# DLRM tower on one core: two PSUM banks for the pair sums, shared banks for the projection, the folds and the first MLP layer

## What was changed

`sum_ps` gets a second bank, and step `k` (and the small matmuls of slot `k`) uses bank `k % 2`; `relu0` is doubled with it. `wide_ps` goes away: the projection writes bank 0 of `outer_ps`, the folds write banks 0 and 1, and the first MLP layer banks 2 and 3, so that the outer rounds wait for what read those banks. The transpose for the first MLP layer now takes the dense columns with it (`z_cat` holds 64 columns of every group, loaded by one DMA) and writes the 64 rows twice, to both halves of the partitions. The first MLP layer then uses row tiles of 64 partitions by turns. Projection, its turning, second fold, first reduce and second spread move to other slots, and ScalarE does the Relu of the first MLP layer ahead of the copies of turned embeddings in its slot.

```diff
...
-PROJ, Z0_FIN, TURN_P, Z0_DIAG, Z0_SUM = 10, 9, 11, 9, 10
-Z_BUILD = (11, 15)
+PROJ, Z0_FIN, TURN_P, Z0_DIAG, Z0_SUM = 11, 9, 13, 9, 10
+Z_BUILD = (11, 16)
 ROUNDS = (12, 16)
-FOLD = (14, 19)
-REDUCE = (15, 20)
+FOLD = (14, 18)
+REDUCE = (16, 20)
 Z_T, HIDDEN1, HIDDEN2, OUTPUT = 21, 23, (25, 28), 31
 LAST_SLOT = PER * (GROUPS - 1) + OUTPUT
 
...
 SIDE_ORDER = sorted([(PER * g + at, what, g) for g in range(GROUPS) for what, at in
                      (("z0", Z0_SUM), ("z_t", Z_T), ("h2a", HIDDEN2[0]), ("h2b", HIDDEN2[1]), ("y", OUTPUT))])
 SIDE_AT = {s: (what, g) for s, what, g in SIDE_ORDER}
+CAT = 3 * F + DENSE
+PROJ_BANK, FOLD_BANK, H1_BANK = 0, (0, 1), 2
 
 
 def group_at(slot, offset):
...
-        relu0 = sb("relu0", [P, PAIR, PAIRS - F])
+        relu0 = sb("relu0", [P, 2, PAIR, PAIRS - F])
...
-        z_cat = sb("z_cat", [P, CAT_RING, 3 * F])
+        z_cat = sb("z_cat", [P, GROUPS, CAT])
...
-        h0 = sb("h0", [3 * F + DENSE, BATCH])
-        w1_sb = sb("w1_sb", [3 * F + DENSE, HID1])
+        h0 = sb("h0", [P, 2, P])
+        w1_sb = sb("w1_sb", [2 * CAT, HID1])
...
         turn_ps = ps("turn_ps", [P, 2, PAIR * E])
-        sum_ps = ps("sum_ps", [P, 512])
+        sum_ps = ps("sum_ps", [P, 2, 512])
         outer_ps = ps("outer_ps", [P, J, 512])
-        wide_ps = ps("wide_ps", [P, 512])
-        z0_ps = sum_ps[:, SUM_COLS:SUM_COLS + F]
-        z_t_ps = sum_ps[0:3 * F, SUM_COLS + F:SUM_COLS + F + P]
-        h2_ps = sum_ps[:, SUM_COLS + F:SUM_COLS + F + P]
-        y_ps = sum_ps[0:1, SUM_COLS + F:SUM_COLS + F + P]
+        SIDE = slice(SUM_COLS + F, SUM_COLS + F + P)
 
...
         def wait_side(eng, slot):
 
-            before = [(kind, n) for at, kind, n in SIDE_ORDER if at <= slot]
-            if before:
-                kind, n = before[-1]
+            earlier = [(kind, n) for at, kind, n in SIDE_ORDER if at <= slot and (slot - at) % 2 == 0]
+            if earlier:
+                kind, n = earlier[-1]
                 done, count = {"z0": (z0_taken, n + 1), "z_t": (h0_ready, n + 1), "h2a": (h2_ready, H2 * n + 1),
                                "h2b": (h2_ready, H2 * n + 2), "y": (y_ready, n + 1)}[kind]
                 eng.wait_ge(done, count)
@@ -238,7 +223,7 @@
             sp.dma_start(sample_sb[:], sample_mask).then_inc(later_in, 16)
             sp.dma_start(fold_sb[:], fold_sel).then_inc(later_in, 16)
             sp.wait_ge(gathered[2], PAIR * 16)
-            sp.dma_start(h0[3 * F:, :], dense_t).then_inc(top_in, 16)
+            sp.dma_start(z_cat[:, :, 3 * F:], dense_b).then_inc(top_in, 16)
             sp.dma_start(w1_sb[:], w_top1).then_inc(top_in, 16)
...
                 if g >= PT_RING:
                     dve.wait_ge(outer_done, ROUND_NO[1, g - PT_RING, TURNS - 1] + 1)
                 nc.vector.transpose(proj_b[:, g % PT_RING, :].rearrange("p (f m) -> p f m", f=F),
-                                    wide_ps[:].rearrange("p (s f) -> p f s", f=F)).then_inc(proj_ready, 1)
+                                    outer_ps[:, PROJ_BANK, :].rearrange("p (s f) -> p f s", f=F)).then_inc(proj_ready, 1)
 
             def reduce_fields(k, g):
 
                 dve.wait_ge(fold_done[k], g + 1)
-                nc.vector.tensor_reduce(z_cat[:, g % CAT_RING, (k + 1) * F:(k + 2) * F],
-                                        wide_ps[:, 0:F * F].rearrange("p (f o) -> p o f", o=F),
+                nc.vector.tensor_reduce(z_cat[:, g, (k + 1) * F:(k + 2) * F],
+                                        outer_ps[:, FOLD_BANK[k], 0:F * F].rearrange("p (f o) -> p o f", o=F),
                                         AX.X, ALU.add).then_inc(z_ready[k], 1)
 
...
                     for t in range(PAIR):
-                        nc.scalar.activation(relu0[:, t, :], sum_ps[:, t * PAIRS + F:(t + 1) * PAIRS], ACT.Relu, bias=bias_sb[:, 0:1],
+                        nc.scalar.activation(relu0[:, k % 2, t, :], sum_ps[:, k % 2, t * PAIRS + F:(t + 1) * PAIRS], ACT.Relu, bias=bias_sb[:, 0:1],
                                              accum_out=pair_sum[:, g % 2, PAIR * i + t:PAIR * i + t + 1]).then_inc(relu0_ready, 1)
-                    own = sum_ps[:, 0:SUM_COLS].rearrange("p (t k) -> p t k", k=PAIRS)[:, :, 0:F]
+                    own = sum_ps[:, k % 2, 0:SUM_COLS].rearrange("p (t k) -> p t k", k=PAIRS)[:, :, 0:F]
                     nc.scalar.activation(own0[:, g % 2, PAIR * i:PAIR * (i + 1), :], own, ACT.Relu,
                                          bias=bias_sb[:, 0:1]).then_inc(relu0_ready, 1)
 
@@ -431,31 +416,32 @@
                 nc.scalar.activation(relu_k[:, k, q, :, :, :].rearrange("p j h n -> p (j h n)"),
                                      outer_ps[:].rearrange("p j n -> p (j n)"), ACT.Relu).then_inc(outer_relu, 1)
 
-            def take_side(what, g):
+            def take_side(slot, what, g):
 
                 if what == "z0":
                     act.wait_ge(z0_done, g + 1)
-                    at_least(act, z_t_done, g - CAT_RING + 1)
-                    nc.scalar.copy(z_cat[:, g % CAT_RING, 0:F], z0_ps).then_inc(z0_taken, 1)
+                    nc.scalar.copy(z_cat[:, g, 0:F], sum_ps[:, slot % 2, SUM_COLS:SUM_COLS + F]).then_inc(z0_taken, 1)
                 elif what == "z_t":
                     act.wait_ge(z_t_done, g + 1)
-                    nc.scalar.copy(h0[0:3 * F, g * P:(g + 1) * P], z_t_ps).then_inc(h0_ready, 1)
+                    at_least(act, h1_done, g - 1)
+                    nc.scalar.copy(h0[:, g % 2, :], sum_ps[:, slot % 2, SIDE]).then_inc(h0_ready, 1)
...
             def relu_hidden1(g):
 
                 act.wait_ge(h1_done, g + 1)
                 at_least(act, h2_done, H2 * g)
                 for i in range(H1):
-                    nc.scalar.activation(h1[:, i * P:(i + 1) * P], wide_ps[:, i * P:(i + 1) * P], ACT.Relu,
+                    src = outer_ps[:, H1_BANK + i % 2, i // 2 * P:(i // 2 + 1) * P]
+                    nc.scalar.activation(h1[:, i * P:(i + 1) * P], src, ACT.Relu,
                                          bias=b_cols[:, i:i + 1]).then_inc(h1_ready, 1)
 
...
                 if slot - 1 in ROUND_AT:
                     relu_round(*ROUND_AT[slot - 1])
-                take_turned(slot + 2)
                 if (g := group_at(slot - 1, HIDDEN1)) is not None:
                     relu_hidden1(g)
+                take_turned(slot + 2)
                 relu_pairs(slot)
                 if slot in SIDE_AT:
-                    take_side(*SIDE_AT[slot])
+                    take_side(slot, *SIDE_AT[slot])
                 squares(slot + 2)
 
         @block.tensor
@@ -485,7 +471,7 @@
 
             def wait_sums_read(slot):
 
-                at_least(pe, relu0_ready, 3 * min(slot, STEPS))
+                at_least(pe, relu0_ready, 3 * min(slot - 1, STEPS - (slot - STEPS) % 2))
 
             def turn(k):
 
@@ -494,8 +480,8 @@
                         wait_gathered(k)
                     at_least(pe, prods_dve, k - 1)
                     for i in range(PAIR * EC):
-                        if i == 2 and k - 3 in SIDE_AT:
-                            wait_side(pe, k - 3)
+                        if i == 2 and k - 4 in SIDE_AT:
+                            wait_side(pe, k - 4)
                         if i == 3:
                             wait_sums_read(k - 2)
                         last = nc.tensor.transpose(turn_ps[:, k % 2, i * P:(i + 1) * P], emb[:, k % EMB_RING, i * P:(i + 1) * P],
@@ -507,7 +493,7 @@
                 if k < STEPS:
                     if k >= STEPS - 2:
                         pe.wait_ge(prods_dve, k + 1)
-                        wait_side(pe, k - 1)
+                        wait_side(pe, k - 2)
                         wait_sums_read(k)
                     pe.wait_ge(prods_other[k % PRODS_RING], N_OTHER * (k // PRODS_RING + 1))
                     x = prods[:, k % PRODS_RING, :].rearrange("p (t c r k) -> p c r t k", t=PAIR, c=EC, r=ROWS)
@@ -516,9 +502,9 @@
                             for s in range(ROWS // 2):
                                 if (c, odd, s) == (1, 1, 2):
                                     wait_gathered(k + 3)
-                                if (c, odd, s) == (1, 1, 3) and k in WIDE_AT:
-                                    wait_wide(pe, *WIDE_AT[k])
-                                last = nc.tensor.matmul(sum_ps[s * 2 * F:(s + 1) * 2 * F, 0:SUM_COLS], w_sb[:, c, odd, :],
+                                if (c, odd, s) == (1, 1, 3) and (g := group_at(k, PROJ)) is not None and g > 0:
+                                    pe.wait_ge(outer_relu, ROUND_NO[1, g - 1, TURNS - 1] + 1)
+                                last = nc.tensor.matmul(sum_ps[s * 2 * F:(s + 1) * 2 * F, k % 2, 0:SUM_COLS], w_sb[:, c, odd, :],
                                                         x[:, c, 2 * s + odd, :, :], start=c == 0 and odd == 0,
                                                         stop=c == EC - 1 and odd == 1)
                     last.then_inc(sums_done, 1)
@@ -527,34 +513,44 @@
 
```

(75 more changed lines are left out.)

## The program it belongs to

```python
e = jnp.stack([tbl_0[ids[:, 0]], ..., tbl_15[ids[:, 15]]], axis=1)      # [2048, 16, 256]
for i in range(3):
    z = jnp.einsum('bfe,bge->bfge', x, xk).reshape(B, F * F, E)         # x = e, xk = e at first
    z = jnp.einsum('bcl,oc->bol', jnp.swapaxes(z, 1, 2), Ws[i]) + bs[i][None, :, None]
    z = jnp.sum(jax.nn.relu(z), axis=-1)
    outs.append(z)
    xk = jnp.broadcast_to(z[:, :, None], (B, F, E))
h = jnp.concatenate([z_of_all_layers, dense_ctx], axis=1)               # [2048, 64]
h = jnp.maximum(h @ W_top1 + b_top1, 0.0)                               # 512
h = jnp.maximum(h @ W_top2 + b_top2, 0.0)                               # 256
y = h @ W_top3
```

## Baseline

| what | value |
| --- | --- |
| time, median of 3 runs | 614.34 us (613.95 to 615.65) |
| the profiled execution | 614.28 us, span 612.5 us |
| TensorE (PE) busy | 566.3 us, 92% of the span |
| VectorE (DVE) busy | 494.5 us, 81%; of this the 128 products of L222 462.2 us, 3646 ns each |
| GpSimd (POOL) busy | 463.1 us, 76% |
| ScalarE (ACT) busy | 437.6 us, 71% |
| mean granted TensorE clock | 0.989 of full speed |
| chain that ended last | PE 68%, DVE 20%, issue 7%, ACT 3%, POOL 2% |

### Profiler output for the unedited kernel

How to read it: one execution, slowest core, us unless ns; L and a number is a source line. 1 busy time by engine, 2 the same in 40 slices (tenths; PEclk the granted TensorE clock), 3 DMA queues, 4 the chain that set the end, 5 groups by cost and what they waited for, 6 DMA issues and landing times.

```text
span 612.5 us, 18145 instructions
## 1 busy us (share of the span) xinstructions
PE 566.3 (92%) x7680; PEld 329.1 (54%) x7680; DVE 494.5 (81%) x220; ACT 437.6 (71%) x1234; POOL 463.1 (76%) x565
## 2 busy tenths in 40 slices
PE   1778889999999999999999999999999999999776
PEld 1334445555555565655556555555556565555444
DVE  5898899888888988888889888888899888887100
ACT  2466677768778776878878777887877786886542
POOL 5989888888878887888878888888878788862000
PEclk9999899999999999999999999999999999999978
DMA  4422222222222222222222122222222222210000
GB/s 98 115 76 73 62 62 71 61 62 63 61 62 63 61 63 63 61 63 61 63 63 65 58 64 62 60 63 61 63 64 63 68 61 59 59 45 1 1 1 2
DMA packets 14788, 35.89 MB, mean 59 GB/s; under 512 B 5921, under 2 KB 6305, under 8 KB 14689
## 3 DMA queue, kind: packets, MB, share of 16 engines
q0 software_dynamic: 12288, 33.57, 19.3%
q1 hardware_dynamic: 2418, 1.16, 0.8%
HBM read 34.70 MB, written 0.01 MB: 57 GB/s over the span
## 4 chain that ended last, share of the span: by engine, by line
PE 68%; DVE 20%; issue 7%; ACT 3%; POOL 2%; DMA 0%; SPq 0%; DVEq 0%; POOLq 0%; ACTq 0%
PE sum_ps L521 29%; DVE prods L222 19%; PE turn_ps L501 9%; PE outer_ps L564 9%; PE wide_ps L585 7%; PE sum_ps L541 5%; PE wide_ps L576 4%; PE outer_ps L559 3%; ACT relu_k L431 2%; POOL emb L262 2%; PE sum_ps L536 1%; PE wide_ps L593 1%; PE sum_ps L547 0%; PE sum_ps L533 0%; DMA id_lim<-id_limits 0%
## 5 line engine op out<-in xcount | busy, mean ns | idle before, releaser
L222 DVE TENSOR_TENSOR prods<-turn_ps,emb_t 128x3360 f32<-128x3360 f32 x128 | 462.2, 3646 | 11.8 <-ACT emb_t L404 8.9
L262 POOL DMA_INDIRECT emb<-tables,rows_sb x256 | 252.1, 985 | 44.9 <-issue 31.1
L521 PE MATMUL sum_ps<-prods,w_sb 128*32 128x272 f32 x4096 | 267.1, 400 | 2.5 <-POOL prods L222 2.3
L521 PEld LDWEIGHTS sum_ps<-prods,w_sb 128*32 128x32 f32 x4096 | 126.0, 110 | 94.0 <-issue 14.5
L421 ACT ACTIVATE relu<-sum_ps,bias_sb 128x120 f32<-128x120 f32 x256 | 91.8, 370 | 100.8 <-PE sum_ps L521 96.6
L272 POOL TENSOR_TENSOR prods<-emb_t 128x256 f32<-128x256 f32 x128 | 94.8, 741 | 53.8 <-ACT emb_t L404 50.3
L431 ACT ACTIVATE relu_k<-outer_ps 128x2048 f32<-128x2048 f32 x64 | 120.9, 1889 | 4.5 <-PE outer_ps L564 4.4
L501 PE MATMUL turn_ps<-ident_sb,emb 128*128 128x128 f32 x512 | 90.7, 295 | 29.7 <-DVE prods L222 10.9
L403 ACT COPY emb_t<-turn_ps 128x512 f32<-128x512 f32 x128 | 76.1, 595 | 44.2 <-PE turn_ps L501 36.2
L501 PEld LDWEIGHTS turn_ps<-ident_sb,emb 128*128 128x128 f32 x512 | 55.1, 143 | 88.8 <-issue 49.0
L411 ACT ACTIVATE prods<-emb_t 128x512 f32<-128x512 f32 x128 | 83.0, 649 | 0.1
(11 more groups left out here) (41 smaller groups left out, 269.2 us busy)
## 6 DMA issues: line engine op xcount, KB each, us to landing
emb<-tables,rows_sb POOLq DMA_INDIRECT x256
w_sb<-w_top SPq DMA_DIRECT2D x1, 512.0 KB
ids_sb<-ids_t SPq DMA_DIRECT2D x1, 128.0 KB, 2.0
h<-dense_t SPq DMA_DIRECT2D x1, 128.0 KB
w_sb<-w_top SPq DMA_DIRECT2D x1, 128.0 KB
ident_sb<-ident SPq DMA_DIRECT2D x1, 64.0 KB
w_sb<-w_cols SPq DMA_DIRECT2D x1, 64.0 KB
wp_sb<-w_proj SPq DMA_DIRECT2D x1, 32.0 KB
```

The source lines that it names most:

```text
L222: eng.tensor_tensor(out, every, shifted, ALU.mult).then_inc(done, 1)
L262: nc.gpsimd.indirect_dma_start(out=emb[:, k % EMB_RING, t * E:(t + 1) * E], out_offset=None, in_=tables, in_offset=bass.IndirectOffsetOnAx ...
L521: last = nc.tensor.matmul(sum_ps[s * 2 * F:(s + 1) * 2 * F, 0:SUM_COLS], w_sb[:, c, odd, :], x[:, c, 2 * s + odd, :, :], start=c == 0 and ...
```

## Timing with the edit

New time over old: 0.9741, so faster.

The kernel went from 614.82 us to 598.83 us (median of 4 runs each, 598.20 to 599.68); the ratio is 0.9741 with a 95% interval of 0.9719 to 0.9762. That is faster, inside the predicted range, and 4 us more than the predicted 12 us. The profiled execution took 599.68 us with a span of 597.9 us.

The account below looks back on a forecast made before the run. The prediction took TensorE to bound the steady part. Its terms, -7.5 + 1.5 - 5 - 2 + 1 = -12 us, gave 602 us, range 593 to 614.

Parts of the forecast that it names:

- TensorE as the bound, and the direction: Steady part: TensorE, busy 36.6 of 37.0 us, binds; less in its queue shortens every group; chance of faster 0.75.
- Row tiles run side by side: First MLP layer: two row tiles save 0.4 to 0.55 us in each of 16 groups, about 7.5 us.
- The wait of 0.31 us for VectorE: Transposes: later reduce and turning remove their 0.31 us wait for VectorE's products in 16 groups, 5 us.
- The second sum bank: Steady part: little left to win from a second bank, since TensorE hardly waits for ScalarE.
- The second transpose for the MLP: MLP transposes: second pair may run beside the first, at worst adds 0.27 us a group; 1.5 us counted in all.
- The fill: Fill and drain: 2 of the 6.0 us of waits for ScalarE's reads go, as VectorE's 3.65 us products bind there.
- New waits: Outer rounds: new waits on bank readers, 1 us set against the gain.
- The strongest rival: Turned projection and second spread 1.3 us late in 16 groups: 21 us eat the gain, 623 us; chance of slower 0.15.

Follow-up runs that it names:

- second comparison: The unmodified changed kernel run once more against the kernel before, on the chip of the last follow-up runs: 599.32 us against 612.50 us, ratio 0.9761.

## Review

### Why the prediction was right, and where its terms were not

**The main cause.** The kernel became 16 us faster (13 us in the second comparison) because in each group of 8 steps one slot, that of the first MLP layer, went from 4.42 to 3.59 us, and two others lost 0.18 us (the one in which VectorE turned the projection ahead of a product) and 0.17 us (one in which the single sum bank had drawn out the transposes). A slot is here the time from one step's transposes to the next. A steady group went from 34.89 to 33.76 us, and the 12 steady groups gave 13.2 of the 14.6 us by which the profiled span fell. Before, the slot of the first MLP layer was held by a chain over VectorE: end of the first fold, for which VectorE stood idle 1.87 us, then reduce (0.43 us), product of the next step (3.66 us), transposes that need the product. TensorE's own work in it was 0.3 to 0.4 us shorter: it stood idle for 0.31 us, and with the long layer but without that chain the slot took 4.03 us. The change took the reduce out from in front of the product and halved the layer, so that both chains became shorter at once, and the second sum bank kept a third chain, over ScalarE's reads of the sums and small matmuls, from holding the transposes behind. Each of the three is needed for the whole gain: with one row tile the ratio to the kernel before was 0.9926, with the reduce in front again 0.9985, with one sum bank 0.9994, against 0.9741 and 0.9761 for the changed kernel in two comparisons. They don't add up: undone one by one they give back 0.70, 0.85 and 0.75 us a group, all three together 0.96.

**TensorE as the bound, and the direction.** The prediction took TensorE for the bound, so that less of its work shortens every group. Right in the main. TensorE was busy 36.6 of 37.0 us before and 37.0 of 37.0 us after, and less of its work meant less time, since the other engines delivered in time: VectorE, with 34.2 of 37.0 us, came off the chain that ended last, in which it had had 20%. A share of 99% was not yet proof that TensorE alone set the length of a slot, though: matmuls overlap in the records, and the chain of waits ran over VectorE twice in each group. In the slot of the first MLP layer less work on TensorE alone earned nothing, as the next paragraph shows.

**Row tiles run side by side: 7.5 us.** The prediction expected two row tiles to save 0.4 to 0.55 us of the first MLP layer in each of 16 groups. Right for the layer. Its 8 passes fell from 1.16 to 0.71 us, and going back to one row tile made its slot 0.44 us longer, which would be 7 us in 16 groups. The Trainium skill, TensorEngine Tiling (Array Packing), section Overview, gives up to 2x for a contraction of at most 64 rows; the trace shows 1.09 / 0.65 = 1.7x by the pieces of the chain of waits. But the term is no saving by itself: with VectorE's reduce put back in front of the product, the kernel took 34.61 us a group with two row tiles and 34.60 with one. TensorE then stood still 0.77 us behind the short layer and 0.32 us behind the long one.

**The wait of 0.31 us for VectorE: 5 us.** The prediction counted the wait of the transposes for VectorE's product, in 16 groups, as a term beside the layer. Its size was near (0.31 us counted; 0.39 us by 4.42 against 4.03 us), but it was what was left of VectorE's chain, which filled the slot of 4.42 us, after TensorE had done its work. So the two terms, 0.78 us a group together, came close to the 0.83 us that the slot gave, since both chains were cut; neither is what its part is worth. Putting the reduce back alone cost 0.85 us a group, which is the wait and the shortened layer together. The same kind of chain, behind the turning of the projection, stood in the kernel before and was not counted; its slot lost 0.18 us. That the later turning took it away is read from the chain and was not tried alone.

**The second sum bank: little in the steady part.** The prediction saw little to win there, as TensorE hardly waits for ScalarE. This step failed. The wait for ScalarE's reads was small in the kernel before: the slot of the first MLP layer was long enough to hide it, and only in one other slot were the transposes drawn out, by 0.17 us. Once the slot of the first MLP layer lasted 3.59 us, one bank would have cost 0.75 us a group: with one bank put back the transposes were cut in two in two slots of the group, and went on 0.05 us after ScalarE had read the small matmul of the slot before. So the prediction left out a cost that the change would have had without its second bank, and a gain of 0.17 us a group that it did have. ScalarE was busy for only 28.2 of 37.0 us in the changed kernel, so it is not the amount of its work that binds with one bank, but when that read comes in its queue. The Trainium skill, Perfetto Trace Analysis, section Optimizing Tensor Performance, advises to rotate matmul groups through PSUM banks so that reading one overlaps the next group's matmuls; in this kernel that paid 0.12 us a group while the slot of the first MLP layer was long and 0.75 us when it was short.

**The second transpose for the MLP: 1.5 us.** The prediction set this against the gain for writing the transposed rows twice. Too much: the two run side by side, 0.44 us against 0.42 us, 0.3 us in 16 groups.

**The fill: 2 us.** The prediction counted 2 of the 6.0 us of waits for ScalarE's reads, in the fill and the drain. Near in size, missed in detail. All 6.0 us lay in the fill; they went, but waits for GpSimd's products grew from 2.3 to 9.3 us. The first group's small matmul came 0.5 us earlier and that of group 2 by 1.6 us. VectorE's products of 3.65 us pace the first steps either way, as was said: seven of them in a row took 25.09 us before and 25.04 us after.

**New waits: 1 us.** The prediction set 1 us against the gain for outer rounds that wait for readers of the shared banks. The waits came to 4.5 us, but not in the steady part: the rounds waited 2.3 us once in the fill for GpSimd's spread and 2.2 us in two places of the drain for ScalarE's Relu of the first MLP layer, while the drain as a whole stayed at 69.3 against 69.2 us. The strongest rival, that the turned projection or the second spread would come 1.3 us late in every group, did not happen: between 124 and 528 us no round of the changed kernel waited for either.

**The sum.** The terms gave -12 us and the kernel gained 16. That they came so near is in part luck, as errors of both signs met. Two waits of 0.17 and 0.18 us a group were not counted, about 4 us in 12 groups, and of the 2.5 us set against the gain hardly anything showed in the steady part. Against that, the layer and the wait were counted in 16 groups, while the full gain came in 12, which is 0.83 x 12 = 10 us instead of 12.5. The links between the terms do not show in this sum, since the change cut all the chains at once; they show when one part is left out, as then most of the gain is lost. Open is why the kernel with one row tile also lost 0.23 us in the slot of the second fold, where ScalarE's Relu of the round came late.

### What to carry to other kernels

Where a bound engine waits a little at the same place in every period, follow the chain behind that wait to where it starts and take its whole length: in this kernel the place lasted as long as the longest chain through it, so work saved on the engine was worth at most the distance to the next chain. There 0.44 us of work earned nothing while the chain over VectorE stood, and a wait of 0.31 us stood for 0.85 us once the work was shorter. A change that shortens one slot can make the next buffer's wait appear; read a buffer's worth from the spacing after the change, not from the waits before it. Undoing parts one at a time shows which are needed; undoing them all together is what shows that they overlap.

### What the runs showed of the hardware

The drain of one and the same kernel differed by 4.3 us with the granted clock of TensorE. Two profiles of the changed kernel, from the first small matmul of group 14 to the end, split at 560 us:

```profile
528.60:560.00 31.40, 28.08 (x402) 16.42 (x400) 18.41 (x10) 21.06 (x57) 8.95 (x13) 1.00 0.02 6
560.00:597.90 37.90, 25.03 (x268) 15.22 (x268) 1.99 (x4) 13.68 (x24) 2.09 (x2) 0.91 0.01 1
```

```profile
527.40:560.00 32.60, 28.31 (x407) 16.57 (x409) 18.41 (x10) 22.02 (x58) 9.08 (x14) 1.00 0.02 6
560.00:601.00 41.00, 29.09 (x268) 17.79 (x260) 1.99 (x4) 12.70 (x22) 1.94 (x2) 0.79 0.00 1
```

In both windows of each profile the third figure from the end is the granted clock. Behind 560 us it is 0.91 and 0.79: a mix of stretches at 2.4 and at 1.2 GHz. In this part TensorE stood idle for up to 2.0 us at a time before rounds and folds, by the same amounts in both profiles, and yet the last fold of the kernel took 1.93 us in the first and 3.64 us in the second. Such differences are as large as some of the effects here, which is why the parts were compared by the length of a steady group, where the clock was 1.00.
